# Moving the products of the mapped rows with the first attention vector from VectorE to GpSimd

### What is the reference?

```python
def _L3_gnn_ref(node_features, edge_features, edge_index, w_W, w_b, ew_W, ew_b, a_W, a_b):
    ...
    lrelu = lambda x: jax.nn.leaky_relu(x, negative_slope=SLOPE)
    h = lrelu(node_features @ w_W + w_b)
    edge_h = lrelu(edge_features @ ew_W + ew_b)
    tgt = edge_index[0]
    nbr = edge_index[1]
    h_i = h[tgt]
    h_j = h[nbr]
    e_ij = jnp.concatenate([h_i, h_j, edge_h], axis=-1) @ a_W + a_b
    seg_max = jax.ops.segment_max(e_ij, tgt, num_segments=N)
    ex = jnp.exp(e_ij - seg_max[tgt])
    seg_sum = jax.ops.segment_sum(ex, tgt, num_segments=N)
    alpha = ex / seg_sum[tgt]
    msg = alpha * h_j
    out = jax.ops.segment_sum(msg, tgt, num_segments=N)
    return lrelu(out)
```

### Which lines change?

The own products are no longer made by VectorE. GpSimd multiplies the up to four rows of a batch by the vector in one instruction, and then adds halves: 256 to 128, to 64, to 32 partial sums for each row, with a wait on its own semaphore between the instructions. It starts a batch when VectorE signals `y_used`. After the last batch VectorE waits for GpSimd and sums the 49 x 32 partial sums of each partition in one reduction.

```diff
+        own_part = flat_src[:, SB * D:SB * D + T * OWN].rearrange("p (t n) -> p t n", n=OWN)
...
+            def own_products(b, q, nt):
+                pool.wait_ge(sem["y_used"], b + (YB[3] + 1))
+                part = own_out[:, 0:nt, :]
+                pool.tensor_tensor(part, tiles(ht, b, nt)[:, :, 0:D], bc[:, 1:2, :].to_broadcast([P, nt, D]),
+                                   ALU.mult).then_inc(sem["own_products"], 1)
+                for i, n in enumerate((P, P // 2, OWN)):
+                    pool.wait_ge(sem["own_products"], b * 4 + (i + 1))
+                    into = part[:, :, 0:n] if n > OWN else own_part[:, nodes_of(b, nt), :]
+                    pool.tensor_tensor(into, part[:, :, 0:n], part[:, :, n:2 * n], ALU.add).then_inc(sem["own_products"], 1)
+                pool.wait_ge(sem["own_products"], b * 4 + 4)
...
             split_last_bias()
+            each_batch(own_products)
             gather(3)
...
-            back_step, back_last = norm_steps("ln_step2", 2), norm_steps("ln_step3", 1)
+            back_step, back_last = norm_steps("ln_step2", 2), lambda b, ins: link(ins)
...
-            def products(b, nt, out, vector, total):
-                for j in range(nt):
-                    t = b * SB + j
-                    ins = v.scalar_tensor_tensor(out[:, j, :], tile_of(ht[:, :, 0:D], b, j), 1.0, bc[:, vector, :],
-                                                 ALU.mult, ALU.mult, accum_out=total[:, t:t + 1])
-                h_step(b, ins)
...
-                if b == NB - 1:
-                    own_products(b, q, nt)
-                products(b, nt, other_out[:, 0], 2, s2)
+                for j in range(nt):
+                    t = b * SB + j
+                    ins = v.scalar_tensor_tensor(other_out[:, 0, j, :], tile_of(ht[:, :, 0:D], b, j), 1.0, bc[:, 2, :],
+                                                 ALU.mult, ALU.mult, accum_out=s2[:, t:t + 1])
+                h_step(b, ins)
...
-            def own_products(b, q, nt):
-                products(b, nt, own_out, 1, s1)
...
                 batch(rows_2, t)
-                if t - 2 < NB - 1:
-                    batch(own_products, t - 2)
-            dve.wait_ge(sem["h_step"], 2 * NB)
+            dve.wait_ge(sem["own_products"], 4 * NB)
+            link(v.tensor_reduce(s1[:, :], own_part, AX_X, ALU.add))
```

More of the change, by code:

```diff
@@ L83 @@
 HW = D + 1
+OWN = 32
 SB = 4
@@ L441, in gnn_program @@
           parts_hi parts_ready
-          ln_step2 ln_step3 job_step1a job_step1b job_step1c job_step0b job_step3b stats_may act_may rows_done scale_ready acc_scaled bn_in
+          ln_step2 own_products job_step1a job_step1b job_step1c job_step0b job_step3b stats_may act_may rows_done scale_ready acc_scaled bn_in
           bn_var bn_sqrt bn_scale bn_applied back_psum back_used s1_ready h_step h_relu c_psum
@@ L2240, in rows_2 @@
                 one_over(3, back_last, b, norms(3)[:, q], nt, b + (ROWS[2] - 1))
-            h_step = norm_steps("h_step", 2)
-            def products(b, nt, out, vector, total):
-                for j in range(nt):
-                    t = b * SB + j
-                    ins = v.scalar_tensor_tensor(out[:, j, :], tile_of(ht[:, :, 0:D], b, j), 1.0, bc[:, vector, :],
-                                                 ALU.mult, ALU.mult, accum_out=total[:, t:t + 1])
-                h_step(b, ins)
+            h_step = norm_steps("h_step", 1)
             def node_rows(b, q, nt):
```

### What does the profiler show before the change?

The page is one execution under the profiler, slowest core; times in us unless marked ns, Lnnn a source line. Parts: engine busy times, 40 slices in busy tenths (PEclk is TensorE's granted clock), DMA queues, the critical chain, the costliest instruction groups (busy, mean ns, idle before and its releaser), DMA issues. The chain is left out here.

```text
span 6380.0 us, 60425 instructions
## 1 busy us (share of the span) xinstructions
PE 3466.2 (54%) x13489; PEld 2575.7 (40%) x13489; DVE 3600.9 (56%) x11636; ACT 1587.4 (25%) x4876; POOL 3863.5 (61%) x4055
## 2 busy tenths in 40 slices
PE   5566666634444444454545445555566556666665
PEld 3444444423333333343434333443344444454444
DVE  7666666654454445455556544444444656666666
ACT  3111111100000001000000012222223456666565
POOL 6666666526666665666666646666663266666663
PEclk8888878855555555556666567777777788777777
DMA  3111211126666665666666623333331233333332
GB/s 98 52 52 54 57 54 52 50 60 186 196 195 197 196 196 175 185 188 188 190 189 191 188 78 93 93 92 93 93 92 49 69 87 93 95 92 91 91 94 62
DMA packets 307827, 740.59 MB, mean 116 GB/s; under 512 B 88393, under 2 KB 116253, under 8 KB 307491
## 3 DMA queue, kind: packets, MB, share of 16 engines
q0 software_dynamic: 230160, 629.44, 34.5%
q1 hardware_dynamic: 77331, 107.50, 5.5%
HBM read 689.24 MB, written 47.41 MB: 115 GB/s over the span
## 5 line engine op out<-in xcount | busy, mean ns | idle before, releaser
L2027 DVE TENSOR_TENSOR ACC<-ps,ACC 128x256 f32 x2352 | 998.5, 425 | 1433.3 <-remote 755.9
L1379 PE MATMUL ps<-ZT_parts,xT_parts 128*128 128x256 f32 x3136 | 858.6, 430 | 939.4 <-DVE ACC L2027 505.7
L799 POOL DMA_INDIRECT ZT<-table,meta_dst x832 | 803.9, 966 | 604.8 <-PE ps L1406 225.6
L1379 PEld LDWEIGHTS ps<-ZT_parts,xT_parts 128*128 128x128 f32 x3136 | 679.7, 302 | 1111.4 <-issue 831.4
L732 POOL DMA_INDIRECT rec_src<-ZT x800 | 767.5, 959 | 487.9 <-DVE ZT L1939 244.2
L799 POOL DMA_INDIRECT ZT<-table,meta_src x784 | 742.8, 947 | 424.3 <-issue 188.8
L799 POOL DMA_INDIRECT ZT_parts<-table,meta_src x784 | 743.0, 948 | 419.4 <-issue 203.7
L799 POOL DMA_INDIRECT ZT_parts<-table,meta_dst x784 | 746.7, 952 | 393.8 <-issue 200.0
L1379 PE MATMUL ps<-ZT,xT 128*128 128x256 f32 x1568 | 542.1, 505 | 361.1 <-DVE ACC L2027 219.7
L1406 PE MATMUL ps<-ZT,xT 128*128 128x256 f32 x1664 | 553.7, 496 | 257.3 <-issue 223.9
L1379 PEld LDWEIGHTS ps<-ZT,xT 128*128 128x128 f32 x1568 | 381.7, 255 | 514.5 <-issue 255.2
(11 more groups left out here) (452 smaller groups left out, 5235.3 us busy)
## 6 DMA issues: line engine op xcount, KB each, us to landing
ACC<-in_edge_attr SPq DMA_DIRECT2D x200, 240.0 KB
ZT<-table,meta_dst POOLq DMA_INDIRECT x832
rec_src<-ZT POOLq DMA_INDIRECT x800
ZT_parts<-table,meta_src POOLq DMA_INDIRECT x784
ZT_parts<-table,meta_dst POOLq DMA_INDIRECT x784
ZT<-table,meta_src POOLq DMA_INDIRECT x784
table<-meta_dst SPq DMA_DIRECT2D x24, 512.0 KB
table<-meta_dst SPq DMA_DIRECT2D x47, 256.0 KB
```

The costliest lines, as they stand in the source:

```text
L799: pool.indirect_dma_start(slot(s), None, rows, bass.IndirectOffsetOnAxis(ap=ids[:, s, 0:1].bitcast(I32), axis=0)).then_inc(gathered[s // G ...
L1379: mm = nc.tensor.matmul(o, chosen, part, start=(i == 0), stop=(i == len(parts) - 1))
L2027: v.tensor_tensor(dst, slot_sum(j), dst, ALU.add).then_inc(sem["added"], 1)
```

### What were the times without the change?

| What | Value |
|---|---|
| Median of 3 runs | 6382.88 us (6379.84 to 6385.93) |
| Profiled execution, its own time | 6381.77 us |
| Span of its records | 6380.0 us |
| Busy: PE, DVE, ACT, POOL | 3466.2, 3600.9, 1587.4, 3863.5 us |
| First to last start of the own products | 4958.1 to 5055.5 us |

### Faster or slower?

Change in run time: +0.37%.

The changed kernel is slower. Over 18 runs each, the kernel before took 6388.57 us (6374.37 to 6409.32) and the changed one 6413.80 us (6396.36 to 6433.87): a ratio of 1.0037 with a 95% interval of 1.0026 to 1.0047, or about 25 us. The profiled execution took 6406.44 us, with a span of 6404.7 us. Between the two profiled executions, the stretch in which the fourth layer's rows are mapped grew from 116.5 us (4954.95 to 5071.42) to 142.4 us (4965.51 to 5107.92), counted from VectorE's first `node_rows` to its first instruction on gathered rows. That is 25.9 us, so the whole loss lies there.

What follows compares the result with a forecast made beforehand. VectorE was taken to set the pace for most batches: nine VectorE-bound batches at 1.3 us, 11.7 us, plus 1.5 us for the tail, made about 13 us of gain. Forecast 6370 us, range 6360 to 6394.

Steps and rivals of the forecast that it cites:

- that fits in 6.9 us: GpSimd's multiplication and additions per batch: about 4.5 us with waits, within the 6.9 us VectorE needs without the own products.
- the strongest way to a slower kernel: GpSimd's reads and VectorE's `other` products block each other: up to 4 us wait per batch, 2 more than removed, 6408 us.
- a time slower by over 0.2%: Whole kernel: outcome slower by over 0.2%, chance 0.20, against 0.46 for faster and 0.34 for within 0.2%.
- VectorE-bound batch: Batch paced by VectorE, 8.83 us apart: without own products VectorE needs about 6.9 us, the period falling by nearly 2 us.
- a denser TensorE: Late in the stage TensorE already limits, at clock 0.64 in one stretch; such clocks may come more often; 1.3 us per batch taken.
- the tail: End of the stage: the last mapped rows no longer wait for own products, a gain of 1.5 us.
- the last reduction: VectorE's final sum of 1568 elements, estimated 1.7 us, before the first gathered rows, where VectorE idled 5.40 us: little cost.

### Why was the prediction wrong?

**The main cause.** The prediction named a time of 6370 us, about 13 us below the 6382.88 us from which it started, with 6360 to 6394 us as its range. The kernel became 25 us slower (6413.80 against 6388.57 us, now over 18 runs each). While GpSimd multiplies or adds from SBUF, a VectorE instruction that takes two tensors from SBUF waits until GpSimd's instruction is over. The change started GpSimd on the signal on which VectorE starts such instructions itself, so their instructions took turns. The unchanged products with the second attention vector went from 421 to 1289 ns each, from 18.0 to 60.6 us in all. Three runs show that this is the cause, and which part of it. With GpSimd filling zeros instead of reading (so without the own products), they took 421 ns and the kernel was at 0.9977 of the time before. With one operand fewer in VectorE's products (a constant for the second vector), these took 416 ns beside the same multiplication on GpSimd. With GpSimd's own work unchanged but started 2.0 us later in a batch, behind the last instruction of the scales, the kernel was at 0.9984 of the time before (0.9973 to 0.9995), so that the later start alone turned a loss into a small gain.

**The page that bears on it.** The Trainium skill, on the page "SBUF — State Buffer" in the section "Who interferes with whom", states that a VectorE instruction with two SBUF inputs contends with a GpSimd instruction that reads SBUF and not with one that only writes, that the port pair which they share is an exclusive lock, and that the order of issue decides who blocks. The traces agree on the first: 1289 ns beside GpSimd's reads and 421 ns beside its writes. They fit the rest. In the changed kernel, where VectorE's first product started 0.11 us ahead, that product kept its length and GpSimd's multiplication took 2360 ns on average. With GpSimd started behind the products, its multiplication started 0.19 us ahead of VectorE's instruction and took 2176 ns, and VectorE's instruction on four elements lasted until it ended. So both sides wait, but only VectorE's wait was long.

**The step that failed.** It was: GpSimd needs about 4.5 us of a batch, "that fits in 6.9 us", hence it costs nothing. The size was about right (2.36 + 1.33 + 0.79 + 0.51 us, 5.0 us), and the conclusion was wrong. Whether an offload is free was judged by the helping engine's busy time against the period, and the question was what the other engine does in those microseconds. The prediction did name the true mechanism as the strongest way to a slower kernel, and its price as up to 4 us of waiting a batch and 2 us net, 6408 us in all, which is 25 us above its start. Measured were 3.54 us on the products, 2.02 us net, and 25 us in all. It gave every way to a time slower by over 0.2% together a chance of 0.20, the smallest of the three, and gave no reason for it. None of the rows that it read shows GpSimd's arithmetic beside a VectorE instruction with two SBUF tensors.

**What the trace of before held.** There was such a meeting, some 90 us ahead of the stage (two lines of the timeline, then the instructions of that line in the whole trace, with the shortest, the median and the longest in ns):

```profile
4864.95 2.87 POOL L760 TENSOR_TENSOR meta_src<-meta_src,unit_tile 128x128 f32<-128x128 f32 x6
4865.62 2.48 DVE L2115 SCALAR_TENSOR_TENSOR ACC<-X,col,ACC 128x256 f32<-128x256 f32 x3
```

```profile
L2115 DVE SCALAR_TENSOR_TENSOR ACC<-X,col,ACC x98: 476/483/1289, 2658.8 to 4867.4; 128x256 f32<-128x256 f32 x98
```

Of 98 instructions with two tensors in SBUF, the three that ran beside GpSimd's subtractions took 1289, 672 and 674 ns. The median of all was 483 ns, and none of the others took more than 509 ns. That alone does not prove a cause, but it put a number on the wait before the change was made.

**What the removal was worth.** The prediction took about 2 us out of each VectorE-bound batch. The trace shows 1.63 us: of the 2.15 us between the scales and the next residual addition, 0.52 us stayed, 0.35 us of it an issue gap that had been hidden. From 8.83 us this leaves 7.20 us, not 6.9 us. The waits come on top: 0.3 us with GpSimd filling zeros (7.51 us), 0.45 us with GpSimd started behind the scales (7.65 us), and 3.65 us in the changed kernel (10.85 us). With GpSimd started behind the products, VectorE's small instruction of the scales waited 1.84 us, but the period rose by only 1.4 us (8.59 us), since the addition behind it no longer had its issue gap.

**TensorE's clock.** The prediction cut the gain of a batch to 1.3 us because a denser TensorE might be granted less clock. That did not happen. With GpSimd started behind the scales, the clock granted from 5008 to 5077 us was 1.00, the upper of the two levels throughout, with TensorE busy for 54.50 of 69.00 us. Before it had been 0.94 from 4955 to 5034 us, with TensorE busy for 58.08 of 79.00 us. In the last part of the stage it was 0.91 (5077 to 5095 us) against 0.77 (5034 to 5055 us). The first nine distances between batches added up to 68.9 us against 79.6 us, 1.2 us each, and what they lack of the nearly 2 us is in the terms above.

**The end of the stage.** The prediction counted 1.5 us of gain for the tail, and little cost for the last reduction. The reduction was right in the changed kernel: it took 1.79 us, and VectorE still idled for 4.83 us for its first gathered rows. The gain did not come. From the last `node_rows` to those rows it took 16.4 us before, 18.9 us in the changed kernel and 19.4 us with GpSimd started behind the scales. There 3.0 of the 13.5 us won between the first and the last `node_rows` were given back. That leaves 10.5 us, and the ratio of 0.9984 is about 10 us.

### What carries over to other kernels?

Before elementwise work moves from VectorE to GpSimd, list what VectorE executes during each of GpSimd's instructions, and look for instructions whose two inputs are both in SBUF. The size of VectorE's instruction does not matter: one on four elements took 2.01 us instead of 0.17 us, so the price is what is left of GpSimd's instruction, once for each meeting. Look for such a meeting in the whole trace of the kernel before, not only in the stage that changes. Start GpSimd on the signal after which VectorE reads PSUM or a single operand (though a plain copy or an added constant can still wait, see below), not on the first signal at which its data is ready; here that moved the kernel from 1.0037 to 0.9984 of the time before.

The reference allows more than a move. A node's own product and `a_b` are added alike to all edges with that target, and the softmax over these edges subtracts their maximum and divides by their sum, so both cancel in `alpha`. The own products need not be computed at all. A kernel without them and without GpSimd's work in their place was not run; the nearest is the one that filled zeros, at 0.9977 of the time before.

### What did the runs show of the hardware?

- The engines alternate instruction by instruction. VectorE's back-to-back products did not keep GpSimd out, and the second, third and fourth product of a batch each waited for one GpSimd instruction (2.39, 1.47 and 0.93 us instead of 0.42 us).
- Small VectorE instructions with a single SBUF operand can wait as well. A copy of four elements took 0.84 us beside the multiplication and 0.57 us beside a memset, and an addition of a constant to four elements took 0.65 us beside GpSimd's additions. The products with an accumulated sum and one operand (416 ns) and the statistics (414 ns) did not wait. The Trainium skill's same section names copies and `tensor_scalar`, without the accumulator, as instructions that can take both ports; the traces fit this, but no run here tells the modes apart.
- GpSimd's float32 products and sums with two inputs took 2176 to 2360 ns for 1024 elements a partition, 1265 to 1328 ns for 512, 724 to 786 ns for 256 and 454 to 509 ns for 128; the longer figures are those of the changed kernel, where it took turns with the products. Filling 1024 elements took 952 ns.
- SyncE's stores of the table go out one after another, and that moves the first gather. In both kernels the four stores of the last full batch were issued 0.63 us apart, and the last tile's 1.03 us behind them. Before, 1.58 us of work, four own products in it, lay between the copy of the last full batch and the last `node_rows` (5053.44 to 5055.02), and now 0.20 us (5088.80 to 5089.00). Counted from the last `node_rows`, the last store is therefore issued after 3.22 us (5092.22) and not after 1.73 us (5056.75), and the first gather starts after 6.29 us and not after 4.33 us. The stores explain 1.49 of these 1.96 us. Between the last store's issue and the gather lay 2.60 us before and 3.07 us in the changed kernel, and the first gather's own instruction took 1.01 us before and 1.71 us there; why these grew stays open.
